# Attention pieces spread over the units with value quads in halves, and a state-space stage with first copies in front and the last sum in the next phase

### What is the reference?

```python
# attention stage: 16 heads of 16
x = x + 0.5 * fft_mix(layernorm(x))
h = layernorm(x) + positional_encoding
q, k, v = [(h @ W + b).reshape(b, s, H, DH) for W, b in ((Wq, bq), (Wk, bk), (Wv, bv))]
attn = softmax(einsum('bshd,bthd->bhst', q, k) / sqrt(DH))
y = h + einsum('bhst,bthd->bshd', attn, v).reshape(b, s, d) @ Wo + bo
x = x + layernorm(y) * gamma + beta
x = x + 0.5 * fft_mix(layernorm(x))
# expert stage: x = x + 0.5 * top2_of_8_experts(layernorm(x))
# state-space stage: d_inner 512, d_state 16
x_b, z = split(layernorm(x) @ w_in)
x_b = silu(causal_conv4(x_b))
B_mat, C_mat = split(x_b @ w_xproj)
dt = softplus(x_b @ w_dt + b_dt)
h[t] = exp(dt[t] * A) * h[t-1] + dt[t] * B[t] * x_b[t]     # for each of 16 states
y = (einsum('bdn,bn->bd', h, C) + D * x_b) * silu(z)
x = x + y @ w_out + residual
# expert stage once more
```

### What was edited?

Attention: each auxiliary operation is cut into pieces, one for a unit or so, for TensorE, ScalarE and VectorE alike; their order becomes prologue, output projection, mixing ahead, last mixing, with buffers of their own for each normalisation. The product of probabilities and values is done in two halves of 256 columns, two units apart. Scaling by gamma, adding x1b and adding the positions move from VectorE to GpSimd. The row maxima are copied by DMAs that ScalarE issues, no longer SyncE; the maxima lead by 24 units, not 28, and the stacks are filled for q before k. The store of the finished row is issued after unit 59, not after unit 28.

State-space: the first copy of B comes ahead of the other copies of a phase, half of the projected blocks are copied behind the first decay; the last state's sum on TensorE moves behind the barrier into the next phase, after that phase's first scan, with a fourth state buffer; dt shares memory with the padded convolution input.

```diff
     UNITS = H * TT
     GU = HG * TT
-    LEAD = 7 * GU // 4
+    LEAD = 3 * GU // 2
     QUADS = UNITS // HG
-    PV_AT = HG + 1
+    PV_AT, PV_HALF = HG, HG + 2
     TURN_AT = HG + 2
...
                 @block.sync
                 def _(sp):
+                    if ahead:
+                        sp.dma_start(x0[:, :, :], token_major(x_d[bass.ds(ahead_row, S), :])).then_inc(t["x_loaded"], 16)
+                    if prologue:
+
+                        ready, each = (t["hi_ready"], t["mid_ready"], t["lo_ready"]), (1, 1, DC)
+                        for part in range(3):
+                            for which, (piece, stack) in enumerate(((q_piece, other["q"]), (k_piece, other["k"]))):
+                                sp.wait_ge(ready[part], each[part] * (which + 1))
+                                for i in range(NPIECE):
+                                    if piece[i] == part:
+                                        sp.dma_start(stack[DH * i:DH * i + DH, :, :],
+                                                     parts[part][:, DC * which:DC * which + DC, :]).then_inc(t["stacked"], 16)
+                    if epilogue:
+                        sp.wait_ge(t["out_ready"], 2)
+                        sp.dma_start(token_major(x_out_d[bass.ds(last_row, S), :]), out[:, :, :]).then_inc(t["x_stored"], 16)
+                    if prologue:
+                        sp.wait_ge(nm_placed[0], 32)
+                    if epilogue:
+                        sp.wait_ge(t["x_stored"], 16)
+
+                @block.gpsimd
+                def _(pool):
+                    def rstd(name):
+                        pool_rstd(nc, pool, ln[name], t["var_ready"], t["rstd_ready"], turn("normed", f"norm_{name}"))
+
+                    if ahead:
+                        pool.wait_ge(t["x_loaded"], 16)
+                        nc.gpsimd.tensor_tensor(x0b[:, :, :], x0[:, :, :], bc(consts["half_bias"]), ALU.add).then_inc(t["x0b_ready"], 1)
+                        rstd("x0")
+                    if prologue:
+
+                        if epilogue:
+                            pool.wait_ge(t["hb_taken"], 2)
+                        nc.gpsimd.tensor_tensor(other["hb"][:, :, :], h[:, :, :], bc(consts["bo"]), ALU.add).then_inc(t["renewed"], 1)
+                    if epilogue:
+                        rstd("y")
+
+                        pool.wait_ge(t["normed_y"], TT)
+                        nc.gpsimd.tensor_tensor(yn[:, :, :], yn[:, :, :], bc(consts["gamma"]), ALU.mult).then_inc(t["x2_base"], 1)
+                        pool.wait_ge(t["x2_base"], 1)
+                        nc.gpsimd.tensor_tensor(y[:, :, :], yn[:, :, :], other["x1b"][:, :, :], ALU.add).then_inc(t["x1b_taken"], 1)
+                    if prologue:
+                        if epilogue:
+                            pool.wait_ge(t["x1b_taken"], 1)
...
+                    def copy_transposed(name, c):
+                        if c == 0 and projected_before[name]:
+                            act.wait_ge(t["tok_done"], 2 * projected_before[name])
+                        act.wait_ge(t["tr_done"], DC * before("transposed", name) + c + 1)
...
                     def place(u):
                         g = complete[u]
                         target = other if g == 0 else cur
-                        sp.wait_ge(t["nm_ready"], 2 * placed_to[u])
+                        act.wait_ge(t["nm_ready"], 2 * placed_to[u])
                         for row, src in ((96, nm_hi), (97, nm_lo)):
-                            sp.dma_start(target["q"][row:row + 1, HG * g:HG * g + HG, :], src[0:HG * TT, g, :]).then_inc(nm_placed[g], 16)
-
...
-                        sp.dma_start(x0[:, :, :], token_major(x_d[bass.ds(ahead_row, S), :])).then_inc(t["x_loaded"], 16)
-                    places = sorted(complete)
-                    if core:
-                        place(places[0])
-                    if prologue:
-
-                        ready = (t["hi_ready"], t["mid_ready"], t["lo_ready"])
-                        for part in range(3):
-                            sp.wait_ge(ready[part], 2)
-                            for i in range(NPIECE):
-                                for which, (piece, stack) in enumerate(((q_piece, other["q"]), (k_piece, other["k"]))):
-                                    if piece[i] == part:
-                                        sp.dma_start(stack[DH * i:DH * i + DH, :, :],
-                                                     parts[part][:, DC * which:DC * which + DC, :]).then_inc(t["stacked"], 16)
-                    if core:
-                        place(places[1])
-                    if epilogue:
-                        sp.wait_ge(t["out_ready"], 1)
-                        sp.dma_start(token_major(x_out_d[bass.ds(last_row, S), :]), out[:, :, :]).then_inc(t["x_stored"], 16)
-                    if core:
-                        place(places[2])
-                    if prologue:
-                        place(places[-1])
-                        sp.wait_ge(nm_placed[0], 32)
-                    if epilogue:
-                        sp.wait_ge(t["x_stored"], 16)
-
...
+                            copy_transposed("h", u - 1)
+                        if prologue and u in (4, 6, 8, 10):
+                            copy_projected((u - 4) // 2)
+                        if prologue and u in (7, 11):
+                            round_projected((u - 7) // 4)
+                        if u - 2 in complete:
+                            place(u - 2)
+                        if epilogue and u in (18, 21):
+                            copy_transposed("o", (u - 18) // 3)
+                        if ahead and u in (29, 31):
+                            copy_transposed("x0", (u - 29) // 2)
+                        if epilogue and u in (50, 51):
+                            copy_transposed("x2", u - 50)
...
-                    def weighted_values(k):
+                    def weighted_values(k, half):
 
                         g, kb = k // TT, k % TT
+                        cols = slice(half * (S // 2), (half + 1) * (S // 2))
                         pe.wait_ge(t["probs_ready"], HG * (k + 1))
                         if k and kb == 0:
                             pe.wait_ge(t["ot_ready"], g)
                         for hg in range(HG):
-                            last = nc.tensor.matmul(ob[32 * hg:32 * hg + 32, :], cur["v"][:, kb, HG * g + hg, :],
-                                                    probs[:, (HG * k + hg) % NPR, :], start=(kb == 0), stop=(kb == TT - 1))
-                        last.then_inc(t["pv_done"], 1)
-
-                    def transpose_tokens(src, name):
...
+                            pe.wait_ge(t["tok_used"], 2 * projected_before[name] - 1 + c)
+                        for q in range(TT):
+                            last = nc.tensor.transpose(pp_banks[c][:, q * P:(q + 1) * P], src[:, q, c * P:(c + 1) * P], ident[:, :])
+                        last.then_inc(t["tr_done"], 1)
+
+                    def project(weights, name, q):
                         pe.wait_ge(t["xt_ready"], DC * turn("transposed", name))
-                        pe_project_tokens(nc, pp_banks, x_t, weights, DC, t["tok_done"])
+                        for c in range(DC):
+                            last = nc.tensor.matmul(pp_banks[q // 2][:, (q % 2) * D:(q % 2 + 1) * D], x_t[:, c, q * P:(q + 1) * P],
+                                                    weights[:, c, :], start=(c == 0), stop=(c == DC - 1))
+                        if q % 2:
+                            last.then_inc(t["tok_done"], 1)
 
                     def epilogue_step(u):
-                        if u == 4:
+                        if u in (16, 20):
                             pe.wait_ge(t["ring_used"], entry[("outputs", -1)])
-                            transpose_tokens(o_tok, "o")
-                        if u == 6:
-                            project(wo, "o")
-                        if u == 24:
-                            pe.wait_ge(t["norm_ready"], 1)
...
-                        if u == 26:
-                            project(mix, "x2")
+                            transpose_tokens(o_tok, "o", (u - 16) // 4)
+                        if u in (23, 24, 25, 26):
+                            project(wo, "o", u - 23)
+                        if u in (49, 50):
+                            pe.wait_ge(t["norm_ready"], TT * (1 + ahead))
+                            transpose_tokens(yn, "x2", u - 49)
+                        if u in (53, 54, 55, 57):
+                            project(mix, "x2", (53, 54, 55, 57).index(u))
 
                     def prologue_step(u):
-                        if u == 8:
-                            transpose_tokens(h, "h")
-                        if u in (10, 11, 12, 13):
-                            i = u - 10
+                        if u in (0, 1):
+                            transpose_tokens(h, "h", u)
...
+                            i, c = (u - 2) // DC, (u - 2) % DC
```

(118 more changed lines are left out.)

219 lines of the change are left out of this document (79 added, 140 removed).

### What does the profiler show before the change?

How to read it: one execution, slowest core, us unless ns; L and a number is a source line. 1 busy time by engine, 2 the same in 40 slices (tenths; PEclk the granted TensorE clock), 3 DMA queues, 4 the chain that set the end, 5 groups by cost and what they waited for, 6 DMA issues and landing times. The chain is left out here.

```text
span 3460.2 us, 31583 instructions
## 1 busy us (share of the span) xinstructions
PE 2753.6 (80%) x9452; PEld 1412.4 (41%) x9452; DVE 2132.8 (62%) x2811; ACT 1245.5 (36%) x2088; POOL 1150.2 (33%) x666
## 2 busy tenths in 40 slices
PE   5687777877569999946878787878888665999993
PEld 3233333332265555522333333433334235655551
DVE  2666767767363223223989898898989976332334
ACT  1244444544312222215545454545455421122220
POOL 1110111110004555511434344343544640355551
PEclk7788888998858999968989999999999985899996
DMA  4312333213171111120000000000000008111115
GB/s 83 49 19 40 44 49 49 32 23 39 39 283 34 45 45 43 45 88 18 0 19 4 21 7 19 13 11 24 0 7 6 0 14 308 31 43 43 46 44 206
DMA packets 96465, 167.29 MB, mean 48 GB/s; under 512 B 14036, under 2 KB 68436, under 8 KB 94676
## 3 DMA queue, kind: packets, MB, share of 16 engines
q1 hardware_dynamic: 78456, 124.01, 14.4%
q0 software_dynamic: 13632, 37.24, 3.4%
q10 hardware_dynamic: 4224, 4.19, 0.3%
HBM read 100.40 MB, written 39.58 MB: 40 GB/s over the span
## 5 line engine op out<-in xcount | busy, mean ns | idle before, releaser
L832 POOL TENSOR_TENSOR mamba_drive<-mamba_dtx,mamba_b_bc 128x1280 f32<-128x1280 f32 x128 | 483.5, 3778 | 701.7 <-ACT mamba_b_bc L920 677.7
L950 DVE TENSOR_TENSOR_SCAN mamba_state<-mamba_decay,mamba_drive 128x2048 f32<-128x2048 f32 x128 | 573.4, 4485 | 49.1 <-POOL mamba_drive L832 41.4
L1558 PE MATMUL moe_h<-moe_w,moe_xs_t 128*128 x1136 | 538.6, 597 | 0.0
L1163 PE MATMUL mamba_ya<-mamba_state,mamba_ident 128*128 128x512 f32 x1024 | 472.2, 606 | 0.0
L435 DVE TENSOR_REDUCE att_negmax<-att_ring 128x1 f32<-128x512 f32 x512 | 333.5, 686 | 223.1 <-PE att_ring L562 214.1
L381 ACT ACTIVATE att_probs<-att_st 128x512 f32<-128x512 f32 x512 | 293.6, 598 | 364.7 <-PE att_st L587 360.6
L912 ACT ACTIVATE mamba_decay<-mamba_dt,mamba_a_neg 128x511 f32<-128x511 f32 x512 | 327.3, 712 | 170.1 <-DVE mamba_state L950 169.6
L956 DVE TENSOR_TENSOR mamba_state<-mamba_state,mamba_cb 128x2048 f32<-128x2048 f32 x128 | 289.6, 2263 | 10.0 <-PE mamba_cb L1063 10.0
L1163 PEld LDWEIGHTS mamba_ya<-mamba_state,mamba_ident 128*128 128x128 f32 x1024 | 200.1, 195 | 225.4 <-issue 219.2
L1488 POOL TENSOR_TENSOR moe_hid<-moe_up,moe_sil 128x512 f32<-128x512 f32 x142 | 179.0, 1260 | 331.7 <-issue 312.9
L587 PE MATMUL att_st<-att_q,att_k 98*128 98x512 bf16 x512 | 213.8, 422 | 93.8 <-DMA att_q<-att_nm_lo 70.0
(11 more groups left out here) (227 smaller groups left out, 3777.9 us busy)
## 6 DMA issues: line engine op xcount, KB each, us to landing
moe_w<-in_w SPq DMA_DIRECT2D x6, 4096.0 KB
att_q<-att_part SPq DMA_DIRECT2D x48, 256.0 KB, 7.8
att_k<-att_part SPq DMA_DIRECT2D x48, 256.0 KB, 9.4
moe_xn<-x_rows SPq DMA_DIRECT2D x8, 1024.0 KB, 7.8
normed_rows<-moe_xn SPq DMA_DIRECT2D x8, 1024.0 KB, 4.9
moe_b<-in_b SPq DMA_DIRECT2D x4, 2048.0 KB
mamba_expert_rows<-pair_rows SPq DMA_DIRECT2D x16, 512.0 KB, 5.6
moe_pair<-pair_rows SPq DMA_DIRECT2D x8, 1024.0 KB, 13.8
```

Source lines behind the costliest of these rows:

```text
L832: nc.gpsimd.tensor_tensor(drive[:, m % 2, :, 0:TP], source["dtx"][:, :, 0:TP], over_blocks(b_bc[:, m % 2, :], TP), ALU.mult).then_inc(t["d ...
L950: nc.vector.tensor_tensor_scan(flat(state[:, n % 3, :, :]), flat(decay[:, n % 2, :, :]), flat(drive[:, n % 2, :, :]), 0.0, ALU.mult, ALU.a ...
L1163: last = nc.tensor.matmul(ya_banks[i], ident[:, :], state[:, n % 3, i, :], start=False, stop=(n == NS - 1))
L1558: last = nc.tensor.matmul(out[:, i % 2, :], xs_t[:, i % 2, c, :], wgt[:, c, bass.ds(e * HID, HID)], start=(c == 0), stop=(c == DC - 1))
```

### How long did it take before?

| what | value |
|---|---|
| time, median of 3 runs | 3458.87 us (3455.71 to 3459.62) |
| the profiled execution | 3461.95 us, its span 3460.2 us |
| mean granted TensorE clock | 0.885 of full speed |
| PE / DVE / ACT / POOL busy | 2753.6 / 2132.8 / 1245.5 / 1150.2 us |

### What did the forecast say?

In attention no engine is full, with TensorE's 78 us per phase a near floor; in state-space VectorE is nearly full. Attention -88 and state-space -31 take 3459 to 3340 us, range 3295 to 3400 with 8 chances in 10.

### Faster or slower?

Faster: a run takes 3.0% less time than it did.

The change took the kernel from 3459.24 to 3353.83 us (medians of 4 runs each; 3347.38 to 3361.93 after): a ratio of 0.9696, 95% interval 0.9671 to 0.972, so 105 us or 3.0% faster. The profiled execution took 3352.96 us.

The account below looks back on a forecast made before the run.

Parts of the forecast that it names:

- 70 us, from giving the maxima's DMA a queue of its own: Attention: a ScalarE queue for the maxima takes away most of a 10 us stop per phase; seven waits, 70 us.
- phase of 100 us with 78 us of TensorE: Attention: a steady phase takes 100 us with 78 us of TensorE, which remains a near floor.
- 28 us more from cut pieces and from work moved to GpSimd: Attention: score buffers bridge auxiliary work, about 3.7 us of VectorE work per phase moves; 4 us more per phase, 28 in all.
- 10 us given back, by ScalarE's issuing and by the row's store late in the phase: Attention: 10 us lost to ScalarE's issuing and to the row's store landing close to the phase's end.
- its case for a slower kernel: Attention: 10 us wait stays, late stores cost 5 us or more, halved products 3 us per phase; about 3490 us; slower: 0.05.
- 29 us for the copy of B in front, seven gaps of 4.17 us: State-space: the gap before the first drive part waits for B's copy, now in front; seven phases, -29 us.
- moving the last state's sum behind the barrier is worth 2 us: State-space: the 4.17 us barrier gap hardly shrinks, and the moved sum costs TensorE the same later; -2 us.

### Why the total was right, and which terms were not

**What decided the outcome.** The kernel got 3.0% faster, 3459 to 3354 us, 72.5 us in attention and 36.9 us in the state-space stage. The main cause is the row maxima's small DMA: it stood behind the stack copies in SyncE's queue, and TensorE stopped about 10 us for it in each of seven phases, 70.0 us in all. With only that DMA moved to ScalarE's queue, the kernel took 3392.4 us and attention was 61.5 us shorter (54.5 us against another trace of the same attention code). The second cause is the first copy of B ahead of the phase's other copies: with it and the split of the projected copies alone the kernel took 3409.25 us, its state-space stage 40 to 48 us less. Two parts of the change lost time, halving the product of probabilities and values (24.4 us) and moving the last state's sum behind the barrier (25.1 us).

**Predicted: 70 us, from giving the maxima's DMA a queue of its own.** Right in cause, slightly large. The wait fell from 70.0 to 2.4 us, and the edit alone gave 55 to 62 us. The new order of the phase removes a part of the same wait: in the changed kernel with the maxima back on SyncE the wait was 32.8 us and attention 20.3 us longer. There the stack copies are all issued before the maxima are ready, yet the small DMA, issued at 438.11, let TensorE go on only at 448.13. So the wait had two parts, one before the issue and one in flight behind the bulk. The prediction's phase of 100 us with 78 us of TensorE was a stretch cut short: the whole phase took 108 us with 84.9 us of TensorE busy, and takes 93 to 98 us now with 82 to 85. It also left out what follows such a wait: TensorE's first scores behind it took 0.61 to 0.64 us each where they otherwise take 0.39 us, and the granted clock from 495 to 502 us was 0.50, the lower of the two levels, 1.2 GHz.

**Predicted: 28 us more from cut pieces and from work moved to GpSimd.** About right in size (35.4 us), and mostly cancelled by the halved product. The changed kernel with whole value products took 844.2 us for attention, where the kernel before with only the queue moved took 879.6 us. Pieces and the work on GpSimd were not tried apart from one another. VectorE's busy time in attention fell from 595.3 to 583.8 us, 1.4 us in each of eight phases, where the prediction counted on about 3.7 us a phase; the three operations of 1.22 to 1.23 us did move, and the rest of its work grew. So what bridged the idle time is argued, not shown.

**Predicted: 10 us given back, by ScalarE's issuing and by the row's store late in the phase.** The size was too small and the place wrong. With the wait for the store moved to the next phase attention was 1.5 us shorter, which the times don't separate. What ScalarE's issuing costs was not tried alone. What gave back was the value product in halves: whole, the kernel took 3325.33 us and attention 24.4 us less. A group of eight matmuls takes 1.07 us with 512 columns and 0.64 us with 256, so halving costs 0.21 us a quad (a quad is four units), 27 us in 128 quads; measured busy time of the product is 168.2 us in halves and 144.8 us whole. About 3 us more went at the loop's jump, where TensorE waited 5.65 us with the halves and 2.47 us with whole products. The prediction named this cost, 3 us a phase, only in its case for a slower kernel. That was the right price (24.4 us over eight phases), and it belonged in the sum. The Trainium skill, "TensorEngine Tiling (Array Packing)", section "Instruction Overhead", puts about 60 cycles of overhead on each matmul. By it eight more matmuls would cost 0.2 us, an estimate at 2.4 GHz, near the 0.21 us. But the trace does not bear the rule out here: at the end of a phase the two halves stand back to back, and these sixteen matmuls took 1.07 us, as long as eight whole ones. What costs is that scores come between the halves, not the number of matmuls.

**Predicted: 29 us for the copy of B in front, seven gaps of 4.17 us.** The cause is right, the size too small: the wait was 55.0 us in 19 places, and the prediction counted one gap a phase. With the copies in front alone, VectorE's wait on B fell from 55.0 to 19.9 us, 35 us. Its additions of expert rows took 7.3 us less in all: in the kernel before some of them ran beside GpSimd's drive and took up to 2.05 us, in this one none took over 0.49 us. Against that kernel's stage, with the fourth state buffer, the shared memory of dt and the spreads of B and C ahead of the transposes too and the sum left in its phase, the stage was 14.2 us shorter still; these three were not separated.

**Predicted: moving the last state's sum behind the barrier is worth 2 us.** This step failed in sign. The changed kernel with the sum back in its phase took 3330.79 us, its state-space stage 1283.3 us where the change had 1308.4: the moved sum costs 25.1 us. The prediction looked at the barrier alone, and saw rightly that GpSimd's last drive ends about where TensorE ends, so little can be had there. It did not follow the work behind the barrier. In the changed kernel the sum of 5.29 us is the first long work of TensorE in the phase, ahead of the transposes of the next row, so these start 5.6 us into the phase instead of 0.4, and the projections, the convolution and the second spread of B queue behind them. The second copy of B comes 23.0 us into the phase instead of 17.9, and the fourth scan 26.6 instead of 21.6 us in. Part is made up later. Over the stage, VectorE's waits ahead of scan, drive part and zs product are 109.7 us with the moved sum and 90.4 us without, and its scans are 4.2 us longer.

**So the total was right by cancellation.** Attention was forecast at -88 and gave -72.5; the state-space stage at -31 and gave -36.9. In attention the gains came as forecast (about 97 us for 98), and the loss was 24.4 us for 10. In the state-space stage the gains were about twice as large as forecast (62 us, or 55 against another trace of the same code, for 29), and the moved sum lost 25.1 us where the forecast had it gain 2. That the total came near is luck in that stage.

### What carries over to other kernels?

Where a small transfer is needed soon, look at what stands ahead of it in its issuer's queue: give it another queue, or bring the bulk ahead of time, and do not count both gains in full. Cutting the main matmul costs time at each place where other work is put in between: price it by the duration of a group at both widths, and look whether halves that stand back to back cost the same. Before moving work across a barrier, follow the first operations of the new phase on each engine to the point where the chain meets the full engine; here the gap at the barrier shrank by 1 us and the rest of the phase moved back by 5.

### What did the runs show of the hardware?

- A 128x8 copy on GpSimd takes 0.19 us, and took 4.32 us beside a scan of 4.42 us on VectorE that started with it. The Trainium skill, "SBUF — State Buffer", section "SBUF: two separate sides", says that VectorE, with two inputs in SBUF against a GpSimd operation that reads SBUF, and GpSimd hold their shared port pair as an exclusive lock for a whole instruction; this row agrees, as the copy ended at 1853.22 with the scan at 1853.23. It cost nothing here, since GpSimd's next drive part waited for that scan in any case.
- A small DMA issued behind bulk copies on the same queue arrived late even when its issue was not held: 10.0 us to TensorE's next matmul, where the median landing is 1.7 us. On ScalarE's queue, beside the same stack copies, the median was 2.0 us and the longest 6.6 us.
- Two groups of eight matmuls of 256 columns took 0.64 us each with scores between them, and 1.07 us together back to back, as long as eight of 512 columns.
- At the loop's jump TensorE started 2.9 to 3.4 us after SyncE in the kernels with the value product in halves, 383.46 and 386.47 us for one. In the kernel before both started at 430.5 us, and so they did in the kernel with the new attention order and whole products (374.94 and 374.75 us). So it comes with the halves and not with the order; it happens once, and why was not tried.
- VectorE's additions of expert rows took 641 ns each on average in four phases of the kernel before and 477 ns with the copies in front, with the same shapes. Four of them took 2.64 us at 1967.95 us, while GpSimd's drive part ran until 1969.12, and 1.66 us at 1939.99 us with GpSimd idle. The same code of the state-space stage took 1345.3 and 1337.9 us in two kernels; these additions differed there by 0.5 us only, so they are not the reason.
